# A differential-attention and ternary-FFN layer: other step distances for the hops of the attention's normalization

**Profiler page.** The page is one execution under the profiler, slowest core; times in us unless marked ns, Lnnn a source line. Parts: engine busy times, 40 slices in busy tenths (PEclk is TensorE's granted clock), DMA queues, the critical chain, the costliest instruction groups (busy, mean ns, idle before and its releaser), DMA issues.

```text
span 2502.0 us, 36243 instructions; the slowest of 8 cores (2481.8 to 2502.0 us)
## 1 busy us (share of the span) xinstructions
PE 1899.7 (76%) x10952; PEld 621.9 (25%) x10952; DVE 1492.9 (60%) x2661; ACT 1353.0 (54%) x1455; POOL 456.1 (18%) x482
## 2 busy tenths in 40 slices
PE   2457994666656576899878889897988998695968
PEld 1122331111111111233223223231322333142423
DVE  3333883555535566566663666567456656658882
ACT  3233665666665555677766667676766777100100
POOL 3222661222212221011111101111111112100000
PEclk8778995555555566899989989997998999697979
DMA  9759884666666843233154523224433322351203
GB/s 196 160 80 243 267 263 143 199 209 202 196 200 192 222 157 94 73 86 97 44 100 126 126 72 102 69 61 94 133 112 88 99 78 55 70 169 42 73 13 110
DMA packets 178845, 319.91 MB, mean 128 GB/s; under 512 B 52380, under 2 KB 89500, under 8 KB 170208
## 3 DMA queue, kind: packets, MB, share of 16 engines
q0 software_dynamic: 55344, 190.86, 27.6%
q1 hardware_dynamic: 123312, 126.73, 19.6%
HBM read 301.77 MB, written 43.01 MB: 138 GB/s over the span
## 4 chain that ended last, share of the span: by engine, by line
PE 41%; DMA 20%; DVE 15%; issue 12%; POOL 5%; ACT 5%; SPq 2%; DVEq 1%; ACTq 0%; POOLq 0%
PE pm L853 7%; PE pv L853 7%; PE pv L830 5%; DMA rAB<-rscr 4%; PE pb L815 4%; PE pz L833 3%; ACT eB L1015 3%; PE pm L867 3%; PE pv L867 3%; DMA rscr<-rec 3%; DMA wmb<-wmod 2%; PE pv L743 2%; DMA qd<-qo 2%; DMA wfp<-wd 1%; DMA yscr<-yt 1%
## 5 line engine op out<-in xcount | busy, mean ns | idle before, releaser
L1013 ACT ACTIVATE eA<-pb,mneg 128x1024 bf16<-128x1024 f32 x512 | 570.6, 1114 | 544.6 <-PE pb L816 544.5
L1015 ACT ACTIVATE eB<-pb,mneg 128x1024 bf16<-128x1024 f32 x512 | 567.1, 1108 | 0.0
L830 PE MATMUL pv<-eA,vv 128*64 128x512 bf16 x1024 | 397.9, 478 | 26.6 <-DVE Bw L1211 25.4
L831 PE MATMUL pv<-eB,vv 128*64 128x512 bf16 x1024 | 398.4, 478 | 0.0
L815 PE MATMUL pb<-qq,kk 32*128 32x512 bf16 x512 | 233.9, 457 | 198.9 <-ACT eB L1015 187.9
L853 PE MATMUL pv<-xqt,wob 128*128 128x512 bf16 x1024 | 259.9, 390 | 14.2 <-DVE xqt L1364 10.5
L853 PE MATMUL pm<-xqt,wob 128*128 128x512 bf16 x1024 | 252.7, 382 | 7.5 <-DVE prod L1388 7.4
L833 PE MATMUL pz<-eA,c_o 128*32 128x512 bf16 x1024 | 242.4, 467 | 0.0
L833 PE MATMUL pz<-eB,c_o 128*32 128x512 bf16 x1024 | 242.3, 467 | 0.0
L816 PE MATMUL pb<-qq,kk 32*128 32x512 bf16 x512 | 238.5, 466 | 0.0
L818 PE MATMUL pb<-qq,kk 32*128 32x512 bf16 x512 | 238.3, 465 | 0.0
(11 more groups left out here) (220 smaller groups left out, 3048.9 us busy)
## 6 DMA issues: line engine op xcount, KB each, us to landing
wfp<-wd POOLq DMA_DIRECT2D x32, 1024.0 KB, 7.3
xt<-wg POOLq DMA_DIRECT2D x16, 1024.0 KB, 8.5
xt<-wu POOLq DMA_DIRECT2D x16, 1024.0 KB, 7.5
kk<-kd SPq DMA_DIRECT2D x128, 128.0 KB, 3.1
wfp<-wg POOLq DMA_DIRECT2D x16, 1024.0 KB, 7.4
vv<-vd SPq DMA_DIRECT2D x64, 256.0 KB, 4.2
rAB<-rscr SPq DMA_DIRECT2D x64, 256.0 KB, 4.4
wfp<-wu POOLq DMA_DIRECT2D x16, 1024.0 KB, 7.5
```

Of the source, the lines that this page charges most:

```text
L830: t.matmul(pv0[0:64, :], va, a[:, hs], start=first, stop=last, tile_position=(0, 0))
L831: t.matmul(pv0[64:128, :], va, b[:, hs], start=first, stop=last, tile_position=(0, 64), skip_group_check=True)
L1013: s_.activation(eA[s % 2][:], pb0[:], AF.Exp, scale=float(SCAL), bias=mneg[:, 2 * p:2 * p + 1]).then_inc(sm("exp_a"), 1)
L1015: s_.activation(eB[s % 2][:], pb1[:], AF.Exp, scale=float(SCAL), bias=mneg[:, 2 * p + 1:2 * p + 2]).then_inc(sm("exp_b"), 1)
```

**Old kernel.**

| | us |
|---|---|
| median of 3 runs | 2507.55 (2503.55 to 2576.05) |
| profiled execution, its own time | 2503.01 |
| its span, slowest core | 2502.0 |
| spans of the 8 cores | 2481.8 to 2502.0 |
| PE busy | 1899.7 (76%) |
| VectorE busy | 1492.9 (60%) |
| ScalarE busy | 1353.0 (54%) |
| GpSimd busy | 456.1 (18%) |
| first and last square `sqn` on GpSimd start at | 475.9 and 2178.3 |
| rounding one block for the down projection (L1437), mean | 0.438 |
| mean granted TensorE clock, share of full | 0.811 |

**Reference program.**

```python
h = _layernorm(x) * (1 + ca) + sa
x = x + ga * attn(h)          # 16 heads, each of two softmaxes of head size 32
h = _layernorm(x) * (1 + cb) + sb
x = x + gb * ffn(h)           # gate, up, down with ternary weights and 8-bit activations
...
# in attn, per head:
w = probs[:, :, 0] - lam * probs[:, :, 1]
attn = jnp.einsum('bhqk,bhkd->bhqd', w, v)
rms = jax.lax.rsqrt(jnp.mean(attn * attn, axis=-1, keepdims=True) + EPS)
attn = attn * rms * subln_g * (1.0 - LAMBDA_INIT)
...
return attn @ Wo
```

**Patch.** With e the step at which a duo ends, MS moves from e + 9 to e + 12, and O from 18 to 22 steps after the end of its tile (and what hangs on it by 4 steps too). The read of the ratios moves in the queue of SyncE from e + 5 to e + 6, GpSimd's part from e + 7 to e + 9, and the last product (`attend`) from 7 to 8 steps after MS, so from e + 16 to e + 20.

```diff
@@ in _schedule, due(key): the first step at which a piece of fill may stand
         if kind == "MS":
-            return duo_end(f) + 9
+            return duo_end(f) + 12
         if kind == "WS":
             return 113
         if kind == "O":
             if key[2] or not f:
-                return 128 * (f + 1) + 18 + key[2]
+                return 128 * (f + 1) + 22 + key[2]
 
             rounded = after(("SC", f - 1), 13)
-            return rounded and max(128 * (f + 1) + 18, rounded)
+            return rounded and max(128 * (f + 1) + 22, rounded)
@@ SyncE, hop: the read of the ratios
-                elif s == e + 5:
+                elif s == e + 6:
                     y.wait_ge(sm("rec_stored"), 16 * (dd + 1))
@@ GpSimd
-            dd = (s - 7 - 16) // 16
-            if s == duo_end(dd) + 7 and 0 <= dd < 32:
+            dd = (s - 9 - 16) // 16
+            if s == duo_end(dd) + 9 and 0 <= dd < 32:
                 normalize(dd)
@@ VectorE, norm_steps
                 elif s == ms + 4:
                     rms(dd)
-                elif s == ms + 7:
+                elif s == ms + 8:
                     attend(dd)
```

**After the run.** The edit saved 1.4% of the run time.

| | before | after |
|---|---|---|
| median, all runs | 2510.61 us (4) | 2497.97 us (4) |
| ratio | | 0.9861, 95% interval 0.9827 to 0.9895 |
| profiled execution, its own time | 2503.01 us | 2472.52 us |
| its span, slowest core | 2502.0 us | 2471.5 us |
| spans of the 8 cores | 2481.8 to 2502.0 us | 2449.1 to 2471.5 us |

Some executions of either kernel had one half of the cores at a lower clock (after: 2520.55 and 2542.01 us); they move the medians and are not in the ratio.

What follows compares the result with a forecast made beforehand. The prediction took TensorE, working its queue in step order, to bound the kernel where the change acts. It summed 2507.5 - 95 + 8, plus 5 us returned in other waits, to about 2425 us, range 2385 to 2470.

Steps and rivals of the forecast that it cites:

- The term "-95 us": TensorE's fill work: mean-square product three steps later gives about 10 us, covering nearly all 107.2 us of waits; 95 us off.
- I count these waits as lost time: TensorE ahead of the mean-square product, 560 to 2200 us: 107.2 us idle counted as lost, since ScalarE idles along.
- 5 us allowed for waits that return: Attention steps: 5 us of the gain was to come back as other waits, on buffers and on VectorE.
- The term "+8 us": Tail: seven or eight more down-projection quantization pieces, about 1.1 us each with rounding, ahead of the last duo's reciprocals; 8 us.
- The clock: Granted clock: lower in slices with less busy TensorE, so filling its gaps should cost no clock; no time in the sum.
- The rival named in the prediction: Waits only handed on to ScalarE's exponentials and VectorE's copies, tail grows 15 us: about 2520 us; no chance of its own.

**Why the prediction was wrong.**

The direction was right, the size was not: 2425 us with a range from 2385 to 2470 was forecast, and the executions behind the ratio, 2472.5 and 2475.4 us, lie just above it. Two terms of the sum were mis-sized, and the first is the main one.

The numbers that follow are means over the 8 cores of a profiled execution. The attention part runs from the first to the last copy of `Bw` on VectorE, and the rest from there to the end; `Bw` is the second of the two copies that empty the accumulators of a head.

**The term "-95 us" for TensorE's waits on the square.** TensorE's waits for the square `sqn` that GpSimd makes were counted as lost time, nearly all to be won by placing the mean-square product three steps later. The wait itself went as said: three more steps took it from 107.0 to 17.6 us per core in the attention part. What failed is the step from it to time, "I count these waits as lost time", with 5 us allowed for waits that return. All waits of TensorE together fell by 39.1 us and the attention part by 49.4 us only. The main cause is that TensorE's wait on GpSimd's square covered other lateness, above all VectorE's at the copies of a head's end. With nothing changed in the kernel before but the wait on the square taken away (the product multiplied a constant, so the output lacks the right normalization), the attention part fell from 1720.4 to 1682.2 us, 38 us of 107, and the kernel took 2464.0 us: TensorE's waits on the copy of `Bw` rose from 27.3 to 84.7 us at once. With the whole change they rose to 53.7 us, and those on VectorE's other results by 20.9 us more. VectorE itself waited longer for transfers in both, 177.6 and 173.5 us in place of 115.7 us (the reads of `rb` and of the sums `zt`, and the weight pieces that it makes ternary). I read it so: while TensorE stood at the square, these transfers landed and VectorE caught up; without that pause TensorE reaches VectorE's results before they are there.

Moving the output projection to 22 and nothing else took 9.2 us off the attention part as well. If the two parts of the change add, which no run shows, the later mean-square product and hops are worth about 40 us there, close to the 38 us of taking the wait away.

How such a wait looks, kernel after, VectorE on core 1 (start us, us, engine, line, what, idle before and its releaser), from the last product of one duo to the copies of the next head, and then TensorE's first product behind them:

```profile
510.01 0.75 DVE L1266 SCALAR_TENSOR_TENSOR attnq<-Aw,gpcol,rb 128x512 bf16<-128x512 f32 x1 [0.80 <-DMA rb<-yscr]
516.60 0.17 DVE L1218 TENSOR_TENSOR zsum<-zt 128x16 f32<-128x16 f32 x1 [5.84 <-DMA zt<-zscr]
...
522.72 2.35 DVE L1115 SCALAR_TENSOR_TENSOR wqn<-wfp,nhcol,wgt 128x2048 fp8e4<-128x2048 f32 x1
525.10 0.68 DVE L1210 COPY Aw<-pv 64x512 f32<-64x512 f32 x1
525.80 0.69 DVE L1211 COPY Bw<-pv 64x512 f32<-64x512 f32 x1
```

```profile
526.74 0.61 PE L830 MATMUL pv<-eA,vv 128*64 128x512 bf16 x1 [4.19 <-DVE Bw L1211]
```

VectorE stood 5.84 us for the sums, the weight pieces behind them shifted, the copies with them, and TensorE waited 4.19 us. The change put VectorE's last product of a duo and the next duo's reciprocals on one step, four steps ahead of the copies; before they were four steps apart.

It is not one cause that makes VectorE late. Starting from the whole change, with its waits on `rb` and `zt` both removed (constants and `Aw` in their place), its waits on the weight pieces rose from 89 to 128 us, and TensorE's on `Bw` moved from 53.7 to 50.1 us (2460.6 us for the kernel). With a third buffer for these pieces added to that, the waits on the pieces fell to 13 us and those on `Bw` to 31.2 us, and waits on the square came back, from 10.7 to 27.7 us. What went with the time over these kernels was the sum of TensorE's waits and no single row: from 355.0 to 322.3, 315.9 and 304.7 us, while the attention part went from 1720.4 to 1682.2, 1671.0 and 1657.8 us (before; before without the wait on the square; whole change; whole change without the waits on `rb` and `zt`). What is missing to the difference is TensorE's busy time, 1364.8 us before and 1358.7, 1354.5 and 1352.6 us in these. What share VectorE's own work has in its lateness was not measured by itself.

**The term "+8 us" for the tail.** The later output projection was to carry seven or eight more blocks of the down projection's quantization past the last attention step, ahead of the last duo's reciprocals. The rest grew by 17.3 us. Moving the output projection to 22 and nothing else gave as much (348.0 to 366.2 us), so this part of the change is enough for it; but that kernel loses it otherwise, with TensorE standing 38.5 us at the last duo's mean-square product, so the whole change's rest is read from its own trace. Wrong was the number of blocks: by the order of the steps 20 blocks of the down projection's quantization stood behind the last copy of `Bw` before, 32 stand there now. That is 4 steps with 3 blocks each, so 12 blocks where "seven or eight" had been counted. The trace has three blocks, scaled and rounded, in 2.8 us, so 12 take 11 us. With the whole change the next-to-last duo's inverse root, 3.4 us, has come to stand there too. VectorE, kernel after, core 1, from the last copy on:

```profile
2088.45 0.69 DVE L1211 COPY Bw<-pv 64x512 f32<-64x512 f32 x1
2089.18 0.17 DVE L1257 TENSOR_SCALAR mt<-mt 128x8 f32<-128x8 f32 x1
...
2092.84 1.90 DVE L1433 TENSOR_TENSOR qtmp<-prod,rstd 128x512 f32<-128x512 f32 x3 [0.24 <-DVE yt L1248]
2094.66 1.09 DVE L1437 TENSOR_SCALAR prod<-qtmp 128x512 bf16<-128x512 f32 x3
2095.66 1.88 DVE L1433 TENSOR_TENSOR qtmp<-prod,rstd 128x512 f32<-128x512 f32 x3
```

Wrong was also what the blocks stand ahead of. The last duo's reciprocals come only 3 us later behind the last copy (core 1: 15.3 against 12.6 us). What comes late is the end of the quantization, 35.3 us behind the last copy in place of 21.4 us, and with it the down projection's first tile and the output projection that stands behind it in TensorE's queue, 66.5 in place of 49.9 us. Between these two ends TensorE also waits for the last duo's square, 6.9 us on each core in place of 2.9 us:

```profile
2129.55 0.59 PE L880 MATMUL pm<-sqn,c_blk 128*128 128x512 bf16 x1 [6.95 <-POOL sqn L642]
```

**The clock** was forecast to cost nothing, and it did not: the cores' means went from 0.81 to about 0.815. The sum had no term for what it might give. TensorE's busy time in the attention part fell by 10.3 us for practically the same products, and moving the output projection alone left it at 1364.2 us; a higher granted clock fits this, but no run separates it.

The net by mean over the cores is +0.5 - 49.4 + 17.3 = -31.6 us, where the forecast had -95 + 8 + 5 = -82 us.

The rival named in the prediction, that the waits are only handed on, was half true: of 89 us that left the square's rows, 50 came back in other rows of TensorE, 47 of them on VectorE and next to nothing (174.8 to 177.4 us) on ScalarE's exponentials. Its 15 us for the tail were closer than the 8 us of the sum. That it would end slower did not happen.

**What to carry to other kernels.**

A wait of the bottleneck engine is worth its length only if every other engine would be ready at the time that it frees. Before such a row is put in a sum, look at what the engines that feed the next step do during the wait: where they work off a queue that the bottleneck meets a few steps later, count on a part only. In this kernel 38 us of 107 came back when the wait alone was taken away. The sum of all waits of the bottleneck engine in the stretch, with its busy time beside it, is the number to compare between two kernels, and what a shift by n steps carries over the end of a stage is n times the work per step, counted by block.

In step-ordered queues, also look at what shares a step. With the small VectorE instructions of the inverse root, 3.2 us, moved from right behind the copies of a head to right ahead of them, together with the store and read of `rb`, TensorE's waits on the copies went from 53.7 to 112.6 us and the gain was gone (2505.0 us, ratio 0.9997). VectorE's wait on `zt` rose as well (35.6 to 98.1 us), so the place of the instructions is one reason and not shown to be the only one.

**What the runs showed of the hardware.**

GpSimd's multiply of the last duo ended only when VectorE's scaling and rounding paused. Kernel after, core 1, lines of both engines put together:

```profile
2111.22 1.89 DVE L1433 TENSOR_TENSOR qtmp<-prod,rstd 128x512 f32<-128x512 f32 x3
2112.11 13.42 POOL L634 TENSOR_TENSOR Aw<-Aw,rAB 128x512 f32<-128x512 f32 x1 [36.27 <-DMA rAB<-rscr]
...
2123.67 0.74 DVE L1437 TENSOR_SCALAR prod<-qtmp 128x512 bf16<-128x512 f32 x2
2125.50 1.25 POOL L635 TENSOR_TENSOR Bw<-Bw,rAB 128x512 f32<-128x512 f32 x1
```

A multiply of the same shape takes 1.25 us; this one spans 13.42 us and ends with VectorE's run, and with the output projection moved alone it took 8.29 us and ended again 1.1 us after VectorE paused. In the kernel before it started 0.9 us ahead of the end of VectorE's run (2173.2 and 2174.0 us), took 1.97 us and ended 1.1 us after it. The Trainium skill, SBUF — State Buffer, section "SBUF: two separate sides", says that VectorE and GpSimd share one pair of ports under an exclusive lock, and that whoever starts first holds it for the whole instruction: a GpSimd instruction, or a VectorE instruction in a two-port mode or, against a GpSimd instruction that reads SBUF, one with two SBUF inputs. The traces agree with that, and go further: over some 25 VectorE instructions in a row GpSimd's multiply did not end. That VectorE's run was the cause is read from three traces and the Trainium skill, and was not tried by a run of its own. What it cost is not shown either. The chain that ended last in the kernel after holds the 13.85 us of this multiply on core 0, and TensorE waited 6.9 us for the square behind it on each core, 2.9 us before: 4 us more is an estimate from these two waits.
